# Feeding the B and C rows of a state-space scan to all partitions by DMA from a DRAM scratch, in place of one-hot matmuls

**Profiler page.** One profiled execution on the slowest core, in us unless ns is written; L12 is line 12 of the kernel. 1 busy time (PEld: TensorE's weight loads), 2 busy tenths in 40 slices (PEclk: granted clock), 3 DMA queues, 4 the chain that ended last, 5 costly groups with the idle time before them and its releaser, 6 DMA issues.

```text
span 533.5 us, 9313 instructions
## 1 busy us (share of the span) xinstructions
PE 496.2 (93%) x3352; PEld 447.1 (84%) x3352; DVE 418.0 (78%) x756; ACT 364.9 (68%) x812; POOL 356.7 (67%) x283
## 2 busy tenths in 40 slices
PE   4785999999999999999999999988999989999993
PEld 1454888988988988988898789778999989999993
DVE  1949888898888987987989998979887635545567
ACT  3898679888888888888889797999523334333220
POOL 2844799977899987799988898779845354302001
PEclk9798799999999999999999999999999999999999
DMA  9600011110011110010011100200100003100002
GB/s 285 207 1 2 0 41 41 40 41 2 0 41 41 39 41 1 1 41 1 1 60 60 60 1 1 60 1 1 61 1 2 1 0 120 60 1 1 1 1 79
DMA packets 16253, 19.21 MB, mean 36 GB/s; under 512 B 2248, under 2 KB 12624, under 8 KB 16208
## 3 DMA queue, kind: packets, MB, share of 16 engines
q1 hardware_dynamic: 15104, 16.00, 9.6%
q10 hardware_dynamic: 1104, 2.62, 1.3%
HBM read 17.57 MB, written 1.05 MB: 35 GB/s over the span
## 4 chain that ended last, share of the span: by engine, by line
PE 68%; DVE 13%; POOL 8%; ACT 6%; issue 3%; DMA 1%; POOLq 0%; DVEq 0%; SPq 0%; ACTq 0%
PE bank L255 16%; PE bank L257 16%; PE bank L256 16%; PE bank L313 4%; PE bank L329 4%; DVE hb L1011 3%; PE bank L340 2%; PE bank L352 2%; PE bank L342 2%; PE bank L341 2%; PE bank L330 2%; POOL rs L1392 2%; POOL wo_hl L1425 1%; DVE ss L928 1%; POOL y_m L1414 1%
## 5 line engine op out<-in xcount | busy, mean ns | idle before, releaser
L1414 POOL TENSOR_TENSOR y_m<-y_m,hb 128x512 f32<-128x512 f32 x64 | 102.9, 1607 | 26.5 <-DVE hb L1016 25.3
L1011 DVE TENSOR_TENSOR_SCAN hb<-dA,hb 128x512 f32<-128x512 f32 x63 | 91.5, 1453 | 2.0
L1405 POOL TENSOR_TENSOR pT<-pT,causal 128x256 f32<-128x256 f32 x64 | 58.8, 924 | 10.4 <-ACT pT L705 10.4
L717 ACT ACTIVATE dA<-delta,a_cur 128x255 f32<-128x255 f32 x126 | 58.6, 533 | 4.4 <-DVE a_cur L991 4.4
L255 PE MATMUL bank<-xhl,wkq 128*128 128x256 f32 x208 | 59.5, 286 | 1.4 <-POOL wkq L1478 1.4
L255 PE MATMUL bank<-wkq,xhl 128*128 128x512 f32 x128 | 57.1, 446 | 3.8 <-POOL wkq L1419 3.5
L257 PE MATMUL bank<-xhl,wkq 128*128 128x256 f32 x208 | 58.8, 283 | 0.0
L256 PE MATMUL bank<-xhl,wkq 128*128 128x256 f32 x208 | 58.8, 283 | 0.0
L1392 POOL TENSOR_TENSOR rs<-ss,mhalf 128x16 f32<-128x16 f32 x16 | 46.6, 2914 | 14.4 <-DVE ss L928 13.9
L257 PE MATMUL bank<-wkq,xhl 128*128 128x512 f32 x128 | 51.7, 404 | 0.0
L760 ACT ACTIVATE wv<-qk 128x512 fp32r<-128x512 f32 x32 | 20.2, 631 | 46.1 <-DVE qk L1155 37.4
(11 more groups left out here) (183 smaller groups left out, 1694.1 us busy)
## 6 DMA issues: line engine op xcount, KB each, us to landing
wraw<-in_experts SPq DMA_DIRECT2D x8, 768.0 KB, 4.9
wraw<-in_wkqv SPq DMA_DIRECT2D x9, 512.0 KB, 3.4
wo_raw<-in_woT SPq DMA_DIRECT2D x4, 512.0 KB, 4.8
wraw<-in_wkqv ACTq DMA_DIRECT2D x3, 512.0 KB, 8.8
y_acc<-in_x SPq DMA_DIRECT2D x1, 1024.0 KB, 8.6
out<-xn SPq DMA_DIRECT2D x4, 256.0 KB, 2.1
o_s<-in_xT ACTq DMA_DIRECT2D x1, 512.0 KB, 4.3
qT<-in_xT ACTq DMA_DIRECT2D x1, 512.0 KB, 6.0
```

Of the source, the lines that this page charges most:

```text
L717: last = act.activation(dst[:, c, 1:T], delta[:, c, u * T + 1:(u + 1) * T], ACT.Exp, scale=a_cur[:, c, j:j + 1])
L1011: dve.tensor_tensor_scan(h, a.rearrange("p c t -> p (c t)"), h, 0.0, ALU.mult, ALU.add).then_inc(s_scan, 1)
L1405: pool.tensor_tensor(d, d, bcast(causal[:, :].rearrange("p (o t) -> p o t", o=1), [P, 2, P]), ALU.mult).then_inc(s_masked, 1)
L1414: pool.tensor_tensor(y, y, hb[:, j % 2], ALU.add).then_inc(s_ysum, 1)
```

**Old kernel.**

| engine | busy us | share of span |
|---|---|---|
| TensorE matmul (PE) | 496.2 | 93% |
| VectorE (DVE) | 418.0 | 78% |
| ScalarE (ACT) | 364.9 | 68% |
| GpSimd (POOL) | 356.7 | 67% |

**Reference program.**

```python
x = layernorm(x + attention(x))        # 16 heads of 128, RMS norm and rope on q and k, softcap 50, causal
x = layernorm(x + ssm(ctx, z=x))       # below
x = layernorm(x + moe(x))              # 8 experts, top 2, silu(x wi_0) * (x wi_1), then wo

# ssm: 256 channels (2 x 128 partitions), 16 states, 256 time steps, 4 sequences
x_dbl = x_proj_w @ u                   # 8 + 16 + 16 rows
dt_lo, Bm, Cm = x_dbl[:8], x_dbl[8:24], x_dbl[24:40]
delta = softplus(dt_proj_w @ dt_lo + b);  A = -exp(A_log)
for each state n:                      # one "step" of the kernel handles one n of one sequence
    h[t] = h[t-1] * exp(delta[t] * A[:, n]) + delta[t] * u[t] * Bm[n, t]
    y[t] += h[t] * Cm[n, t]
y = (y + D * u) * silu(z)
```

**Change tried.** The projected rows `xd_s` are no longer split into high and low parts. SyncE writes the 32 rows of B and C of each half to a DRAM scratch (4 DMAs of 16 rows each), and for each of the 64 steps reads one B row and one C row back into all 128 partitions with one DMA (2 KB for each partition, 256 KB for the step), into one of four SBUF buffers `bc`. Such a read waits until the step four before has been multiplied out. The spread matmuls, the one-hot columns, and the copies `a_cur` and `f_cur` of a group's scale columns are gone; ScalarE reads `a_s` and `f_s` with the group's offset. SyncE's loads of weights are woven into the reads of the rows. TensorE waits for the four writes before its first unit, as the rows lie in the tile that holds the attention's probabilities later.

```diff
-        pv_bank, bc_bank = bank[6], bank[7]
+        pv_bank = bank[6]
...
-        xd_hl = sb("xd_hl", [P, 2, N], F32R)
-        xd_st = xd_hl[:, 0, :]
-        sel = sb("sel", [P, 2 * G], F32R)
-        a_cur = sb("a_cur", [P, NC, G])
+        bc = sb("bc", [P, RING, 2, T])
...
-            for low in (0, LOW):
-                sp.dma_start(xp_w[:, :, low:low + DR + 2 * DS], x_projT.rearrange("(c p) n -> p c n", p=P)).then_inc(s_small, 16)
+            sp.dma_start(xp_w[:, :, 0:DR + 2 * DS], x_projT.rearrange("(c p) n -> p c n", p=P)).then_inc(s_small, 16)
...
+            def group_weights(i):
                 for x_ in range(3):
-
-                    sp.wait_ge(s_split[x_], KD * (i + 1))
-                    sp.dma_start(wq_raw[:, x_], wkqv[i + 1, x_].rearrange("(k p) n -> p k n", p=P)).then_inc(s_wraw[x_], 16)
-                sp.wait_ge(s_wosplit, KD * (i + 1))
-                sp.dma_start(wo_raw[:, :, :], woT[i + 1].rearrange("(h p) n -> p h n", p=P)).then_inc(s_wo, 16)
-            for x_ in range(3):
-                sp.wait_ge(s_split[x_], KD * GROUPS)
-            for e in range(E):
-                if e >= 2:
+                    sp.wait_ge(s_split[x_], KD * i)
+                    sp.dma_start(wq_raw[:, x_], wkqv[i, x_].rearrange("(k p) n -> p k n", p=P)).then_inc(s_wraw[x_], 16)
+
+            def output_weights(i):
+                sp.wait_ge(s_wosplit, KD * i)
+                sp.dma_start(wo_raw[:, :, :], woT[i].rearrange("(h p) n -> p h n", p=P)).then_inc(s_wo, 16)
+
+            def expert_weights(e):
+                if e < 2:
+                    for x_ in range(3):
+                        sp.wait_ge(s_split[x_], KD * GROUPS)
+                else:
                     sp.wait_ge(s_esplit, 3 * (e - 1))
                 sp.dma_start(wf_raw[e % 2].rearrange("p (a n) -> p a n", n=D),
                              experts[e].rearrange("(a p) n -> p a n", p=P)).then_inc(s_eraw[e % 2], 16)
+
+            def write_rows(half):
+                sp.wait_ge(s_xds, half + 1)
+                for s in range(2):
+                    src = xd_s[DR + s * DS:DR + (s + 1) * DS, half * 512:(half + 1) * 512].rearrange("p (b t) -> p b t", b=2)
+                    sp.dma_start(rows[2 * half:2 * half + 2, :, s, :].rearrange("b s t -> s b t"), src).then_inc(s_rows, 16)
+
+            def read_rows(U, j):
+                n = U * 4 + j
+                if n == 0:
+                    sp.wait_ge(s_rows, 16 * 2)
+                if n == 2 * 4:
+                    sp.wait_ge(s_rows, 16 * 4)
+                if n >= RING:
+                    sp.wait_ge(s_bcfree, n - RING + 2)
+                sp.dma_start(bc[:, n % RING], rows[U % B, (U // B) * G + j].partition_broadcast(P)).then_inc(s_bc[n % RING], 16)
+
+            write_rows(0)
+            for j in range(RING):
+                read_rows(0, j)
+            write_rows(1)
+            group_weights(1)
+            for U in range(1, GROUPS * B):
+                i, u = U // B, U % B
+                for j in range(4):
+                    read_rows(U, j)
+                    if U == LAST * B - 1 and j == 2:
+                        expert_weights(0)
+                        expert_weights(1)
+                if u == 2 and i < LAST:
+                    output_weights(i + 1)
+                if u == 3 and i + 2 < GROUPS:
+                    group_weights(i + 2)
+                if U == LAST * B:
+                    expert_weights(2)
+                if U == LAST * B + 2:
+                    expert_weights(3)
+            for e in range(4, E):
+                expert_weights(e)
...
-            def spread(U, i, u, j):
-
-                if u == 0 and j == 0:
-                    pe.wait_ge(s_cur, i + 1)
-                pe.wait_ge(s_bcfree, U * 4 + (j + 1))
-                for s in range(2):
-                    one_hot = bcast(sel[:, s * G + j:s * G + j + 1], [P, P])
-                    last = pe.matmul(bc_bank[:, s * T:(s + 1) * T], one_hot, xd_st[:, u * T:(u + 1) * T],
-                                     start=True, stop=True)
-                last.then_inc(s_bc, 1)
...
-            pe.wait_ge(s_xdhl, 1)
+            pe.wait_ge(s_rows, 16 * 4)
...
-            def split_xdbl(half):
-                at = slice(half * 512, (half + 1) * 512)
-                dve.wait_ge(s_xds, half + 1)
-                dve.tensor_copy(xd_st[:, at], xd_s[:, at]).then_inc(s_xdhi, 1)
-                dve.wait_ge(s_xdhi, half + 1)
-                dve.tensor_tensor(xd_st[LOW:P, at], xd_s[LOW:P, at], xd_st[LOW:P, at].bitcast(F32),
-                                  ALU.subtract).then_inc(s_xdhl, 1)
...
-            def group_columns(i):
-
-                for s in range(2):
-                    row = i * G + (DR + s * DS)
-                    dve.tensor_tensor(sel[:, s * G:(s + 1) * G], ident[:, ds(row, G)], ident[:, ds(row + LOW, G)], ALU.add)
-                dve.tensor_scalar(a_cur[:, :, :], a_s[:, :, ds(i * G, G)], 1.0, None, ALU.mult).then_inc(s_cur, 1)
-
             def bx(ap):
                 return bcast(ap.rearrange("p (o t) -> p o t", o=1), [P, NC, T])
 
             def scan_in(U, u, j):
                 if u == 2 and j == 0:
                     dve.wait_ge(s_du[1], 1)
-                dve.wait_ge(s_bc, U * 4 + (j + 1))
+                n = U * 4 + j
+                dve.wait_ge(s_bc[n % RING], 16 * (n // RING + 1))
                 dve.wait_ge(s_ysum, U * 4 + (j + 1))
-                dve.tensor_tensor(hb[:, j % 2], du[:, :, u * T:(u + 1) * T], bx(bc_bank[:, 0:T]), ALU.mult).then_inc(s_dbu, 1)
+                dve.tensor_tensor(hb[:, j % 2], du[:, :, u * T:(u + 1) * T], bx(bc[:, n % RING, 0, :]), ALU.mult).then_inc(s_dbu, 1)
 
             def scan(U, j):
                 dve.wait_ge(s_dbu, U * 4 + (j + 1))
@@ -1013,7 +1014,7 @@
 
             def scan_out(U, j):
                 dve.wait_ge(s_scan, U * 4 + (j + 3))
-                dve.tensor_tensor(hb[:, j % 2], hb[:, j % 2], bx(bc_bank[:, T:2 * T]), ALU.mult).then_inc(s_bcfree, 1)
+                dve.tensor_tensor(hb[:, j % 2], hb[:, j % 2], bx(bc[:, (U * 4 + j) % RING, 1, :]), ALU.mult).then_inc(s_bcfree, 1)
...
-            dve.tensor_scalar(f_cur[:, :], f_s[:, 0:G], SCORE_SCALE, None, ALU.mult).then_inc(s_fcur, 1)
+            dve.tensor_scalar(f_s[:, :], f_s[:, :], SCORE_SCALE, None, ALU.mult).then_inc(s_fac, 1)
...
-            dve.wait_ge(s_ready, 2)
-            dve.wait_ge(s_const, 1)
-            group_columns(0)
...
+    rows = nc.dram_tensor("rows", (B, DS, 2, T), F32, kind="Internal").ap()
```

More of the change, by code:

```diff
@@ L17 @@
 I32 = mybir.dt.int32
-ds = bass.ds
 P = 128
@@ L39 @@
 HI, LO = 0, 1
-LOW = 64
+RING = 4
 K, Q, V = 0, 1, 2
@@ L49, in build @@
 def build(nc, xT, x, wkqv, woT, qw, kw, cosT, sinT, ctxT, in_projT, channels, x_projT,
-          dt_projT, gate, experts, out):
+          dt_projT, gate, experts, rows, out):
     with ExitStack() as ctx:
@@ L68, in build @@
         f_s = sb("f_s", [P, HEADS])
-        f_cur = sb("f_cur", [P, G])
         xhl = sb("xhl", [P, 2, KD, N], F32R)
@@ L167, in build @@
         s_const, s_ones = sem("constants_made"), sem("ones_made")
-        s_inproj, s_conv, s_u, s_xdbl, s_xds, s_xdhi, s_xdhl = (sem(n) for n in (
-            "inproj_done", "conv_tap", "u_ready", "xdbl_done", "xdbl_copied", "xdbl_high", "xdbl_split"))
+        s_inproj, s_conv, s_u, s_xdbl, s_xds, s_rows = (sem(n) for n in (
+            "inproj_done", "conv_tap", "u_ready", "xdbl_done", "xdbl_copied", "rows_written"))
         s_dt, s_z, s_e, s_w, s_ln, s_drop, s_delta = (sem(n) for n in (
@@ L184, in build @@
         s_pv, s_rz, s_onorm = sem("pv_done"), sem("z_inverted"), sem("o_normed")
-        s_fcur, s_ystart = sem("score_factors"), sem("y_started")
-        s_cur, s_bc, s_bcfree, s_dA, s_dbu, s_scan, s_ysum = (sem(n) for n in (
-            "group_columns", "bc_spread", "bc_used", "dA_ready", "dbu_ready", "scanned", "y_summed"))
+        s_ystart = sem("y_started")
+        s_bc = [sem(f"bc_loaded{r}") for r in range(RING)]
+        s_bcfree, s_dA, s_dbu, s_scan, s_ysum = (sem(n) for n in (
+            "bc_used", "dA_ready", "dbu_ready", "scanned", "y_summed"))
         s_mid, s_gate, s_gt, s_tg, s_x2, s_x2T, s_x2c, s_logit = (sem(n) for n in (
@@ L229, in _ @@
             sp.dma_start(y_acc[:, :, :, :], x.rearrange("(b t p) d -> p b t d", p=P, t=NT)).then_inc(s_xacc, 16)
-            for i in range(GROUPS - 1):
+            def group_weights(i):
                 for x_ in range(3):
-                    sp.wait_ge(s_split[x_], KD * (i + 1))
-                    sp.dma_start(wq_raw[:, x_], wkqv[i + 1, x_].rearrange("(k p) n -> p k n", p=P)).then_inc(s_wraw[x_], 16)
-                sp.wait_ge(s_wosplit, KD * (i + 1))
-                sp.dma_start(wo_raw[:, :, :], woT[i + 1].rearrange("(h p) n -> p h n", p=P)).then_inc(s_wo, 16)
-            for x_ in range(3):
-                sp.wait_ge(s_split[x_], KD * GROUPS)
-            for e in range(E):
-                if e >= 2:
```

(34 more changed lines are left out.)

**Estimate beforehand.** TensorE bounds before; after the change VectorE and GpSimd, waiting for each other, bound at about 22.7 us a unit. Units add 8 us, the start saves 4 us: 4 us more, 540 us, 8 times in 10 between 522 and 554 us.

**Effect.** Run time went up by 6.9%.

The kernel after took 574.28 us (574.16 to 575.67, 4 runs) against 536.63 us before (535.91 to 537.47, 4 runs): a ratio of 1.0688, 95% interval 1.0653 to 1.0723. It is 38 us slower. The profiled span is 572.1 us.

The account below looks back on a forecast made before the run.

Parts of the forecast that it names:

- Price of a multiply: VectorE's 8 multiplies a unit, now with two SBUF operands, collide with GpSimd: 0.3 us more each.
- The scan: VectorE's scan: 1.23 us beside other GpSimd work, 1.77 us beside its addition, taken as collision evidence; no change counted.
- The spare time: VectorE and GpSimd, some 2.5 us spare per 22 us unit, absorb most added work; units grow 0.5 us, 8 us over 15.
- GpSimd: overestimated: GpSimd in each unit: held up by as much as VectorE or more, to 22 us.
- The matmuls that went: Two matmuls fewer per step on TensorE, 0.24 us each step: 15 us over 64 steps, 1.0 us a unit.
- the strongest case for the other side: Collisions fit into idle time, TensorE stays the bound, 15 us and part of the start go: 520 us; chance faster 0.35.
- The start: Before the first unit VectorE, which sets the start, loses the split and column copies: an estimated 4 us less.
- The transfers: Row DMAs run four steps ahead on mostly idle queues and cost nothing.

**Why the direction was right and the size wrong.**

**Main cause.** The change moved the second operand of VectorE's 128 multiplies from PSUM to SBUF. From there each waits until a GpSimd instruction that it finds running has ended, and GpSimd, busy for 88% of the stretch from 66 to 190 us before and 84% after, waits for them in turn. In the kernel before, with nothing but this operand moved and no row transfer at all, the time was 575.75 us, as long as the changed kernel's 574.28 us. In the changed kernel, with both multiplies reading PSUM and all transfers kept, it was 532.05 us.

**Price of a multiply: the number right, the way to it not.** The prediction took 0.3 us more for each of the 128. They went from 0.68 us to 0.94 and 1.06 us, by 0.26 and 0.38 us. A multiply that found GpSimd idle, or at a power of few numbers, stayed at 0.69 us or less; the longest took 1.77 us. So the mean is a mixture of undisturbed multiplies and of ones that waited for the rest of a GpSimd instruction. The prediction read the size of the collision from two places of the kernel before, and both say something else. The scan of 1.77 us at 313.92 us it laid to the addition to y_m beside it, but what held the scan up was GpSimd's split of a weight, which ended at 314.62 us; the addition waited for the scan. And the 2.01 us of a multiply of 1024 elements are the mean of one of 1.22 us and one of 2.80 us. The difference was then halved for 512 elements, but the wait is what is left of GpSimd's instruction, whatever the size of VectorE's. That the price came out is in part luck.

```profile
313.33 1.29 POOL L1425 TENSOR_TENSOR wo_hl<-wo_raw,wo_hl 128x512 fp32r<-128x512 f32 x1
```

```profile
44.47 2.80 DVE L954 TENSOR_TENSOR delta<-du,y_m 128x1024 f32<-128x1024 f32 x1
...
49.24 1.22 DVE L954 TENSOR_TENSOR delta<-du,y_m 128x1024 f32<-128x1024 f32 x1
```

**The scan: a term that was left out.** The prediction used the scan as its evidence that two SBUF operands collide, and then put its change at nothing without a reason. It rose from 1.45 to 1.67 us, 13.6 us over 63 scans, a third of the loss in size. Nearly all of the rise lies in 40 of the scans: in both kernels 40 started during a GpSimd instruction other than a power, but these found 0.56 us of it left on average before and 0.85 us after, and took 1.61 and 1.93 us. The other 24 took 1.23 us at most in both. The timeline of the changed kernel shows one way how more comes to be left: a multiply of 0.97 us holds up GpSimd's split of a weight, which therefore ends at 114.25 us, 1.11 us after the scan behind the multiply has started, and that scan takes 2.19 us. That each longer rest comes about in this way is argued from such places, and not shown: with both multiplies back in PSUM the scan fell to 1.53 us and not to 1.45 us.

**The spare time: the step that failed.** The prediction saw that VectorE and GpSimd each had about 2.5 us to spare in a unit of 22 us, let the added work fill most of it, and counted only what went over: 0.5 us a unit. The unit grew by 2.4 us. The windows from the first multiply of the scan to the last, 16 units, before and then after (length, then busy us of TensorE, its weight loads, VectorE, ScalarE and GpSimd):

```profile
54.56:404.46 349.90, 341.22 (x2258) 306.53 (x2257) 312.47 (x537) 282.20 (x670) 294.52 (x225) 0.99 0.08 26
```

```profile
54.27:443.16 388.89, 340.32 (x2130) 294.14 (x2129) 359.08 (x525) 284.84 (x670) 318.06 (x225) 0.98 0.20 64
```

VectorE went from 19.5 to 22.4 us busy a unit, where the prediction had 21.8 us, and from 2.3 to 1.9 us idle, where it left 0.9 us. So the time that was not filled was the larger miss, and VectorE's busy time, with the scan in it, the smaller. The kernels between show the same. With both multiplies reading PSUM the changed kernel took 532.05 us, with the multiply by B alone reading SBUF 553.54 us, with both 574.28 us. The first step made VectorE busy for 27.3 us more and the span 21.3 us longer, the second 19.9 and 19.9 us. Idle time took up 6 us of 47, where the prediction would have had nearly all of the first step go into it.

The idle time lies at hand-overs between the engines. The waits of the kernel before and of the changed one show it (waiting instruction, the one waited for, us in total, times, longest). Before:

```profile
POOL y_m L1414 <- DVE hb L1016: 25.3, 17, 2.9
DVE rz L1021 <- PE bank L342: 23.8, 31, 1.8
...
PE bank L340 <- POOL pT L1405: 3.7, 3, 2.1
```

After:

```profile
POOL y_m L1405 <- DVE hb L1017: 51.8, 37, 2.9
...
DVE rz L1022 <- PE bank L380: 20.9, 21, 1.6
...
PE bank L378 <- POOL pT L1396: 19.9, 16, 3.0
```

VectorE's `rz`, the reciprocal of the sums of the attention, waits for TensorE's product with the values. This wait only went from 23.8 to 20.9 us, though VectorE had more to do, since TensorE had become late in its turn: it waits 19.9 us for GpSimd's masks (`pT`), against 3.7 us before. That the longer instructions of one engine stretch the whole loop in this way fits all the times; no run changed a hand-over by itself.

**GpSimd: overestimated.** It was given 22 us a unit, held up as much as VectorE. Its additions to y_m took 1.56 us, even less than the 1.61 before, and its masks went from 0.92 to 1.11 us. From the first multiply to the last it is busy for 318.06 us, which is 19.9 us of a unit of 24.3. What it got more of is waiting for VectorE (25.3 to 51.8 us).

**The matmuls that went: overestimated.** They were counted as 15 us less for TensorE, and in the strongest case for the other side as 15 us of time. With them gone, both multiplies at 0.68 us and the scan 0.07 us longer than before, the kernel took 532.05 us, 6 us (1.1%) less than the kernel before beside it, 538.49 us, and not 520 us. From the first multiply to the last TensorE's busy time fell by 9.2 us, from 341.2 to 332.0 us, and its idle time rose by 6.4 us, from 8.7 to 15.1 us. In the chain of waits that ended last ScalarE's share went from 6% to 11% and GpSimd's from 8% to 10%. TensorE's 123.84 of 124 us busy said that it was never idle there, and not that the others were far behind. How much of the 15 us the row transfers ate up is not shown, as no run has the matmuls out and the transfers out as well.

**The start: no gain.** The prediction gave 4 us for the split and the column copies that were dropped before the first unit. The first multiply of the scan started at 54.56 us before and at 54.27 us after, 0.3 us earlier. VectorE had 4.7 us less to do in the first 40 us (21.00 to 16.28 us busy), but it waits for ScalarE: for the logarithm 1.52 us before the instruction that follows it, against 0.45 us before. The rows of the kernel before and of the changed one:

```profile
40.32 2.50 DVE L945 SCALAR_TENSOR_TENSOR xn<-xn,delta 128x512 f32<-128x512 f32 x4 [0.45 <-ACT du L644]
```

```profile
40.03 2.50 DVE L960 SCALAR_TENSOR_TENSOR xn<-xn,delta 128x512 f32<-128x512 f32 x4 [1.52 <-ACT du L663]
```

**The transfers: none of the loss.** They were said to cost nothing. No multiply waited for one, the kernel before with SBUF operands lost as much without any transfer, and the changed kernel with all 16 MB of them and PSUM operands took 1.1% less than the one before. A few us that they might have taken from the gain of the matmuls are not excluded.

**What to carry to other kernels.**

Before an operand of a VectorE instruction is moved from PSUM to SBUF, look at what GpSimd does meanwhile: if VectorE then reads two SBUF operands, each such instruction may wait for the end of a GpSimd instruction, and it delays the next one there. The price is what is left of GpSimd's instruction, so look at how long GpSimd's instructions are, and look at single rows: a mean mixes held-up and undisturbed ones. Do not let idle time of an engine in a tightly coupled loop pay for work added to it: here 41 of 47 us of added work came through as time. And the gain from relieving the busiest engine can end early: of 15 us counted some 6 came (the interval is 4 to 9 us), with two other engines busy for 109 of 124 us.

**What the runs showed of the hardware.**

- The exclusion goes both ways, and the one that comes second runs when the first has ended: GpSimd's addition to y_m took 2.19 us where it started during a scan and 1.27 us undisturbed, and the scan took 2.19 us where it started during GpSimd's split of a weight and 1.22 us undisturbed. All 38 scans of the changed kernel that found more than 0.14 us of such an instruction left took this rest plus 1.08 us, and all 81 such multiplies the rest plus 0.54 to 0.55 us.
- With one operand in PSUM the same multiply never waited: all 128 of the kernel before took 0.66 to 0.69 us.
- Powers on GpSimd are one-sided. A scan and a multiply that ran inside a power of 16 numbers took their undisturbed 1.23 and 0.68 us. The power of 8 numbers, though, took 1.64 us where no scan or multiply was running at its start, and 2.55 us where it started during a scan. By the Trainium skill, page "SBUF — State Buffer", section "SBUF: two separate sides", whichever of the two instructions starts first has the shared pair of ports for its whole length. For a power that starts first this trace differs: the multiply inside it took 0.68 us, and the measurement decides.

The rows for powers, from the timeline of the changed kernel (VectorE's two rows, then GpSimd's):

```profile
106.91 0.68 DVE L1002 TENSOR_TENSOR hb<-du,bc 128x512 f32<-128x512 f32 x1
107.62 1.23 DVE L1012 TENSOR_TENSOR_SCAN hb<-dA,hb 128x512 f32<-128x512 f32 x1
```

```profile
106.53 2.91 POOL L1383 TENSOR_TENSOR rs<-ss,mhalf 128x16 f32<-128x16 f32 x1
```

and of the kernel with powers in place of the additions:

```profile
112.17 2.19 DVE L1014 TENSOR_TENSOR_SCAN hb<-dA,hb 128x512 f32<-128x512 f32 x1
```

```profile
113.24 2.55 POOL L1408 TENSOR_TENSOR pow<-ones,mhalf 128x8 f32<-128x8 f32 x1
```
